# Written-out programs with an own order of stages per engine, and work moved between the engines

## The diff under test

The loops and the slots go. Each engine's program is written out for all 16 groups, with an order of stages of its own, and waits that name the groups on which each stage depends. One bank of PSUM takes both turned tiles of the second part (h1 and p), and the weighted sum gets two banks. ScalarE makes both masks as squares, adj squared for the one-hot and (adj - 1) squared for the mask, with accumulated sums for the test. The second norm moves from VectorE to GpSimd, and the copy of hW with its bias row from TensorE and ScalarE to VectorE. A column of ones in hW makes the weighted sum give the softmax sums too. VectorE forms `steep` of four graphs in one instruction. x has six tiles, and the result is written over x1, which has eight. The first tile of x is loaded in two halves, the filler products after the first nine are gone, and the score weights are loaded by ScalarE's queue. The diff, cut to its core:

```diff
-RING = 4
+X_RING = 6
+ADJ_RING = 4
+Y_RING = 8
+
+ONES = D
+STEEP = D + 1
+HW_COLS = D + 2
...
         b_hg = bank("b_hg", 1024)
+        b_pv = bank("b_pv", 1024)
         b_e = bank("b_e")
-        b_pT = bank("b_pT")
-        b_h1 = bank("b_h1")
+        b_turn = bank("b_turn")
         b_v = bank("b_v")
         b_agg = bank("b_agg")
-        b_pv = bank("b_pv")
...
-        def mask(pool, S, j, g):
-            if has(j, g):
-                r = g % 2
-                wait(pool, S, "scores", lin(j, g, plus=-1))
-                apart(pool, j, passed)
-                pool.tensor_scalar(masked[r][:, :], adj[g % RING][:, :], 0.0, None, ALU.is_equal)\
-                    .then_inc(S["masked"], 1)
...
-        def one_hot(pool, S, j, g):
-            if has(j, g):
-                r = g % 2
-                pool.wait_ge(S["adj_in"][g % RING], dma_round(j, g))
-                wait(pool, S, "agg", lin(j, g, plus=-1))
-                apart(pool, j, passed)
-                pool.tensor_scalar(onehot[r][:, :], adj[g % RING][:, :], 1.0, None, ALU.is_equal)\
-                    .then_inc(S["onehot"], 1)
...
-        def count_plain(act, S, j, g):
-            if has(j, g):
-                act.wait_ge(S["adj_in"][g % RING], dma_round(j, g))
-                wait(act, S, "counted", lin(j, g))
-                col = lin(j, g)
-                at = counted[:, col:col + 1] if isinstance(col, int) else counted[:, bass.ds(col, 1)]
-                nc.scalar.activation(counted_out[:, :], adj[g % RING][:, :], ACT.Square, bias=minus_half[:, 0:1],
-                                     accum_out=at).then_inc(S["counted"], 1)
...
-        def hw_to_sbuf(act, S, j, g):
-            if has(j, g):
-                r = g % 2
-                act.wait_ge(S["hw"], lin(j, g, plus=1))
-                wait(act, S, "pv", lin(j, g, plus=-1))
-                wait(act, S, "logits", lin(j, g, PER, -PER))
-                nc.scalar.activation(hW[r][:, :, :], hg_view[:, :, 0:D + 1], ACT.Copy).then_inc(S["hwS"], 1)
...
-        def pool_slot(pool, S, j, c):
-            mask(pool, S, j, c)
-            one_hot(pool, S, j, c + 1)
-            inverse_deviation(pool, S, j, c + 2, 0)
-            inverse_deviation(pool, S, j, c, 1)
-            if not is_last(j, c - 3):
-                add_attention(pool, S, j, c - 3)
...
+        def second_deviation(pool, S, g):
+            r = g % 2
+            pool.wait_ge(S["stats1"], g + 1)
+            wait(pool, S["xn1"], g - 1)
+            pool.tensor_scalar(neg_mean[r][:, :], mv[1][r][:, :, 0], -1.0, 0.0, ALU.mult, ALU.add)
+            pool.tensor_scalar(var_eps[1][r][:, :], mv[1][r][:, :, 1], EPS, 1.0, ALU.add, ALU.mult).then_inc(S["var_eps1"], 1)
+            pool.wait_ge(S["var_eps1"], g + 1)
+            pool.tensor_tensor(rstd[1][r][:, :], var_eps[1][r][:, :], minus_half[:, :], ALU.pow).then_inc(S["rstd1"], 1)
...
+        def second_norm(pool, S, g):
+            r = g % 2
+            pool.wait_ge(S["rstd1"], g + 1)
+            wait(pool, S["h1_turned"], g - 1)
+            for b in range(PER):
+                ins = pool.tensor_scalar(graph(xn1[r], b), graph(x1[g % Y_RING], b), neg_mean[r][:, b:b + 1],
+                                         rstd[1][r][:, b:b + 1], ALU.add, ALU.mult)
+            ins.then_inc(S["xn1"], 1)
...
+        def add_attention(pool, S, g):
+            r = g % Y_RING
+            pool.wait_ge(S["att"], g + 1)
+            pool.tensor_tensor(x1[r][:, :], att[g % 2][:, :], x1[r][:, :], ALU.add).then_inc(S["y"], 1)
...
+        def relu_second(act, S, g):
+            act.wait_ge(S["h1_turned"], g + 1)
+            wait(act, S["scores"], g - 1)
+            wait(act, S["hw"], g - 1)
+            nc.scalar.activation(h1T[g % 2][:, :], b_turn[:, :], ACT.Relu).then_inc(S["h1T"], 1)
...
+        def one_hot(act, S, g, exact):
+            act.wait_ge(S["adj_in"][g % ADJ_RING], 16 * (g // ADJ_RING + 1))
+            wait(act, S["agg"], g - 1)
...
+            else:
+                nc.scalar.activation(onehot[g % 2][:, :], adj[g % ADJ_RING][:, :], ACT.Square,
+                                     accum_out=squares[:, 0, g:g + 1]).then_inc(S["onehot"], 1)
...
+        def mask(act, S, g, exact):
+            act.wait_ge(S["adj_in"][g % ADJ_RING], 16 * (g // ADJ_RING + 1))
+            wait(act, S["scores"], g - 1)
...
+            else:
+                nc.scalar.activation(masked[g % 2][:, :], adj[g % ADJ_RING][:, :], ACT.Square, bias=minus_one[:, 0:1],
+                                     accum_out=squares[:, 1, g:g + 1]).then_inc(S["masked"], 1)
...
+        def exponentials(act, S, g):
+            r = g % 2
+            wait(act, S["p_turned"], g - 1)
+            for b in range(PER):
+                act.wait_ge(S["logits"], PER * g + b + 1)
+                ins = nc.scalar.activation(graph(p[r], b), graph(logits[r], b), ACT.Exp, bias=neg_max[r][:, b:b + 1],
+                                           scale=-1.0)
+            ins.then_inc(S["p"], 1)
...
+        def residual(dve, S, g, more):
+            r = g % Y_RING
+            dve.wait_ge(S["agg"], g + 1)
+            wait(dve, S["y_out"][r], 16 * (g // Y_RING))
+            if more is None:
+                nc.vector.scalar_tensor_tensor(x1[r][:, :], b_agg[:, :], 0.0, x[g % X_RING][:, :], ALU.max, ALU.add)\
+                    .then_inc(S["x1"], 1)
...
+        def hw_to_sbuf(dve, S, g):
+            dve.wait_ge(S["hw"], g + 1)
+            wait(dve, S["pv"], g - 1)
+            nc.vector.tensor_tensor(hW[g % 2][:, :, :], hg_view[:, :, 0:HW_COLS],
+                                    hw_row[:, :].unsqueeze(1).to_broadcast([128, PER, HW_COLS]), ALU.add)\
+                .then_inc(S["hwS"], 1)
...
+        def scores_to_logits(dve, S, g):
+            r = g % 2
+            dve.wait_ge(S["hwS"], g + 1)
+            dve.wait_ge(S["scores"], g + 1)
+            nc.vector.scalar_tensor_tensor(by_graph(steep), by_graph(b_e), SLOPE - 1.0,
+                                           hW[r][:, :, STEEP:STEEP + 1].to_broadcast([128, PER, D]), ALU.mult, ALU.max)\
+                .then_inc(S["steep"], 1)
+            wait(dve, S["p"], g - 1)
+            dve.wait_ge(S["steep"], g + 1)
+            for b in range(PER):
+                nc.vector.tensor_tensor_reduce(graph(logits[r], b), graph(b_e, b), graph(steep, b), -1.0, 3.0e38,
+                                               ALU.add, ALU.min, neg_max[r][:, b:b + 1]).then_inc(S["logits"], 1)
...
+        def invert_sums(dve, S, g):
+            dve.wait_ge(S["pv"], g + 1)
+            wait(dve, S["att"], g - 1)
+            nc.vector.reciprocal(rinv[g % 2][:, :], pv_view[:, :, ONES]).then_inc(S["rinv"], 1)
...
+        def pool_program(pool, S):
...
+            first_deviation(pool, S, 10)
+            second_deviation(pool, S, 7)
+            second_norm(pool, S, 7)
+            add_attention(pool, S, 4)
+            first_deviation(pool, S, 11)
...
+            second_norm(pool, S, 15)
+            add_attention(pool, S, 12)
+            add_attention(pool, S, 13)
+            add_attention(pool, S, 14)
...
+        def scalar_program(act, S, first):
+            one_hot(act, S, 0, exact=not first)
+            one_hot(act, S, 1, exact=not first)
+            relu_first(act, S, 0)
+            mask(act, S, 0, exact=not first)
+            if first:
+                fold_queries_keys(act)
+            mask(act, S, 1, exact=not first)
+            gate_tanh(act, S, 0)
+            if first:
...
+            gate_tanh(act, S, 8)
+            pT_to_sbuf(act, S, 4)
+            mask(act, S, 7, exact=not first)
+            relu_first(act, S, 9)
+            exponentials(act, S, 5)
+            attention(act, S, 4)
+            v_to_sbuf(act, S, 6)
+            pT_to_sbuf(act, S, 5)
+            one_hot(act, S, 10, exact=not first)
+            gate_tanh(act, S, 9)
...
+            exponentials(act, S, 15)
+            attention(act, S, 14)
+            pT_to_sbuf(act, S, 15)
+            attention(act, S, 15)
...
+        def vector_program(dve, S, first, more=None):
...
+            first_statistics(dve, S, 10)
+            residual(dve, S, 7, more)
+            second_statistics(dve, S, 7)
+            gated_values(dve, S, 8)
+            first_norm(dve, S, 10)
+            scores_to_logits(dve, S, 5)
+            invert_sums(dve, S, 4)
+            hw_to_sbuf(dve, S, 6)
+            first_statistics(dve, S, 11)
...
+            hw_to_sbuf(dve, S, 15)
+            if first:
+                flag_all(dve)
+            scores_to_logits(dve, S, 15)
+            invert_sums(dve, S, 14)
+            invert_sums(dve, S, 15)
+            add_last_attention(dve, S)
...
+        def turn_second(pe, S, g, after):
+            pe.wait_ge(S["xn1"], g + 1)
+            wait(pe, S["h1T"], g)
+            wait(pe, S["pT"], after)
+            turn(b_turn, xn1[g % 2]).then_inc(S["h1_turned"], 1)
...
+        def turn_p(pe, S, g, after):
+            pe.wait_ge(S["p"], g + 1)
```

(108 more changed lines are left out.)

1230 lines of the change are left out of this document (760 added, 470 removed).

## The program it belongs to

```python
h = maximum(layernorm(x), 0)
hw = h @ W_loop.T;  g = hw @ Wg_loop.T
x = x + relu((adj.T == 1) @ ((hw + b_loop) * sigmoid(g + bg_loop)))

h = maximum(layernorm(x), 0)
hW = h @ W_w.T + W_b
q = hW @ Q_w.T + Q_b;  k = hW @ K_w.T + K_b
e = q @ k.T / sqrt(128)
e = where(e >= 0, e, 0.2 * e)
e = where(adj == 0, -1e9, e)
x = x + relu(softmax(e) @ hW)
```

## The kernel as it stood

| quantity | before |
|---|---|
| median of three runs | 173.53 us (172.78 to 176.03) |
| the profiled execution: time, span | 172.25 us, 170.5 us |
| TensorE matmul busy | 149.2 us, 88% |
| TensorE weight load busy | 122.9 us, 72% |
| VectorE busy | 137.3 us, 81% |
| ScalarE busy | 113.6 us, 67% |
| GpSimd busy | 109.9 us, 64% |
| chain that ended last | TensorE 40%, VectorE 33%, issue 13%, ScalarE 4% |

### Its profile

How to read it: one execution, slowest core, us unless ns; L and a number is a source line. 1 busy time by engine, 2 the same in 40 slices (tenths; PEclk the granted TensorE clock), 3 DMA queues, 4 the chain that set the end, 5 groups by cost and what they waited for, 6 DMA issues and landing times.

```text
span 170.5 us, 3947 instructions
## 1 busy us (share of the span) xinstructions
PE 149.2 (88%) x973; PEld 122.9 (72%) x988; DVE 137.3 (81%) x639; ACT 113.6 (67%) x339; POOL 109.9 (64%) x122
## 2 busy tenths in 40 slices
PE   6667949799999999999999999999999999968830
PEld 2335837688888887888888787878888889756620
DVE  0687896989898989898989898999999967664520
ACT  3123294757878687777878786878787878658460
POOL 3348686566595959595969687877777748162020
PEclk9999999999999999999999999999999999999995
DMA  3890205040332324041324142424202020103013
GB/s 90 242 281 3 62 25 166 0 124 1 101 90 74 113 64 126 29 141 33 113 67 131 45 123 61 123 62 123 62 0 62 0 62 4 57 18 109 0 37 103
DMA packets 26962, 13.31 MB, mean 78 GB/s; under 512 B 1344, under 2 KB 26944, under 8 KB 26944
## 3 DMA queue, kind: packets, MB, share of 16 engines
q1 hardware_dynamic: 26512, 12.92, 26.2%
q10 hardware_dynamic: 432, 0.20, 0.4%
HBM read 8.91 MB, written 4.19 MB: 77 GB/s over the span
## 4 chain that ended last, share of the span: by engine, by line
PE 40%; DVE 33%; issue 13%; ACT 4%; DMA 3%; POOL 3%; DVEq 1%; ACTq 0%; SPq 0%; POOLq 0%
DVE pool_of_tiles L477 14%; PE b_agg L655 8%; PE b_h L603 6%; DVE bn L467 5%; PE b_e L690 4%; PE b_pT L603 4%; DVE steep L509 4%; PE b_hg L623 4%; PE b_v L665 4%; PE b_hg L677 4%; DVE logits L514 3%; DMA pool_of_tiles<-in_x 3%; DVE mv L472 2%; POOL rstd L334 2%; DVE neg_max L514 2%
## 5 line engine op out<-in xcount | busy, mean ns | idle before, releaser
L477 DVE TENSOR_SCALAR pool_of_tiles<-pool_of_tiles,mv,rstd 128x128 f32<-128x128 f32 x128 | 42.4, 442 | 3.4 <-POOL rstd L334 3.4
L334 POOL TENSOR_TENSOR rstd<-var_eps,minus_half 128x4 f32<-128x4 f32 x32 | 33.5, 1047 | 2.7
L427 ACT ACTIVATE p<-logits,neg_max 128x128 f32<-128x128 f32 x64 | 25.4, 397 | 13.4 <-DVE neg_max L514 13.4
L331 POOL TENSOR_SCALAR var_eps<-mv 128x4 f32<-128x4 f32 x32 | 8.5, 266 | 39.5 <-DVE mv L472 39.5
L623 PE MATMUL b_hg<-w_hg,pool_of_tiles 128*128 128x256 f32 x128 | 32.8, 379 | 0.0
L467 DVE BATCH_NORM_STATS2 bn<-pool_of_tiles 128x6 f32<-128x128 f32 x128 | 27.7, 277 | 5.9 <-DMA pool_of_tiles<-in_x 5.8
L623 PEld LDWEIGHTS b_hg<-w_hg,pool_of_tiles 128*128 128x128 f32 x128 | 24.2, 189 | 4.4
L324 POOL TENSOR_TENSOR pool_of_tiles<-att,pool_of_tiles 128x512 f32<-128x512 f32 x15 | 19.1, 1272 | 10.0 <-ACT att L377 10.0
L509 DVE TENSOR_SCALAR steep<-b_e,hW 128x128 f32<-128x128 f32 x64 | 20.8, 346 | 5.2 <-PE b_e L690 4.7
L305 POOL TENSOR_SCALAR masked<-adj 128x512 bf16<-128x512 int32 x16 | 24.2, 1510 | 0.9 <-PE b_e L690 0.9
L315 POOL TENSOR_SCALAR onehot<-adj 128x512 f32<-128x512 int32 x16 | 23.8, 1489 | 1.3
(11 more groups left out here) (102 smaller groups left out, 251.9 us busy)
## 6 DMA issues: line engine op xcount, KB each, us to landing
pool_of_tiles<-in_x SPq DMA_DIRECT2D x16, 256.0 KB, 2.9
adj<-in_adj SPq DMA_DIRECT2D x16, 256.0 KB, 3.2
out<-pool_of_tiles SPq DMA_DIRECT2D x15, 256.0 KB, 2.3
out<-pool_of_tiles SPq DMA_DIRECT2D x2, 128.0 KB, 3.3
rows<-in_L_gnn_b_loop ACTq DMA_DIRECT2D x1, 64.0 KB, 3.2
rows<-in_L_gnn_bg_loop ACTq DMA_DIRECT2D x1, 64.0 KB, 4.0
W_loop<-in_L_gnn_W_loop SPq DMA_DIRECT2D x1, 64.0 KB, 3.8
rows<-in_L_gnn_W_b ACTq DMA_DIRECT2D x1, 64.0 KB, 4.7
```

Of the source, the lines that this page charges most:

```text
L334: pool.tensor_tensor(rstd[k][:, :], var_eps[k][:, :], minus_half[:, :], ALU.pow)\
L427: ins = nc.scalar.activation(graph(p[r], b), graph(logits[r], b), ACT.Exp, bias=neg_max[r][:, b:b + 1], scale=-1.0, accum_out=p_sum[r][:, ...
L477: ins = nc.vector.tensor_scalar(graph(tile_out, b), graph(tile, b), mv[k][:, b, 0:1], rstd[k][:, b:b + 1], ALU.subtract, ALU.mult)
```

## A guess before measuring

The prediction took TensorE to set the pace in the middle and latency to limit the end, with gaps at the start. Its terms summed as 173.5 - 5 - 2 - 5.5 + 1 = 162 us, range 152 to 171 us.

## On the chip

The changed kernel takes 157.91 us (median of five, 157.67 to 159.64) against 173.31 us: a ratio of 0.917, with a 95% interval from 0.912 to 0.921, or 15.4 us less. Executions of one kernel come in a faster and a slower state; every ratio here compares the fast ones alone, and every median is that of all executions.

The account below looks back on a forecast made before the run.

Parts of the forecast that it names:

- TensorE sets the pace, all else lies off the path: Middle of the run: TensorE, busy 24.3 of 25 us, sets the pace; only its 5 us saving lies on the path.
- The bias products: hW step on TensorE: dropping 32 bf16 products, 0.11 us between starts, plus issue gaps before weight loads, saves 5 us.
- Slack on VectorE: Middle of the run: more slack on VectorE removes part of TensorE's 3% of waits, worth 2 us.
- The ends: Start and end of the run: stages of several groups overlapping in an order written for them give back 5.5 us of latency.
- The last group's norm on GpSimd: End of the run: normalisation on GpSimd costs about 1 us more than four times 0.44 us on VectorE.
- The way in which it could have been slower: Shared h1/p bank and fixed orders make TensorE wait 1.0 us a group, no latency gained: about 182 us; slower: 0.08.

## Review

### Why the prediction was right or wrong

The forecast was 162 us, in a range from 152 to 171; 157.9 us were measured against 173.3. The direction and the range held. The mechanism held only in part.

**The main cause.** In the changed kernel TensorE never waits in the middle, and its own work sets the pace, 8.11 us a group of four graphs; in the kernel before a group took about 8.78 us, because the two engines waited for each other: over the whole of its trace TensorE's products stood idle 8.2 us for VectorE's norms, and VectorE 9.5 us for TensorE's relational sums and scores. In the changed kernel TensorE's products wait 1.3 us in all for VectorE. Putting the 32 bf16 bias products back into the changed kernel raised the period from 8.11 to 8.33 us, exactly their own cost; taking them out of the old kernel, with its loops written out, left it at 8.39 to 8.40 us. It takes both halves of the change to get there. With only the second norm put back on VectorE the changed kernel took 170.5 us, 0.997 of the kernel before on the same chip. With the changed kernel's work in the old slot order it took 189 us, and 176 us after a wait behind ScalarE's exponentials was removed: slower than before, with less work on every engine. The 13 periods from 34 to 146 us add up to 113 us in the kernel before and would be 105.4 us at 8.11 us each: some 7.5 us. The rest of the 15.4 us lies at the start and the end, where TensorE went without real work for 25.6 us before (13.6 and 12.0) and 19.7 us after (10.3 and 9.4).

**"TensorE sets the pace, all else lies off the path" was the step that failed.** TensorE's work alone was not the limit in the middle: 0.22 us a group less of it gave no shorter period. VectorE's work was on the path too, 33% of the chain that ended last against TensorE's 40%. The prediction read TensorE's lead from 24.3 us busy in 25. But that busy time hides short waits, and VectorE, at 23.5 us, stood idle only 0.48 us in a slot, 0.30 us of it between its own statistics. The Trainium skill, "Perfetto Trace Analysis", section "Identifying the Most-Contended Engine", says that the busy share of the matmuls is not a good measure of how close TensorE is to its roofline, and takes the busy share of the weight loads, beside the rate of useful work, in its place. The traces agree: 25.00 us of products in 25 both with the old order and less work (weight loads 21.49 us) and after the change (22.22 us). In the kernel before the weight loads stood at 21.00 us, below VectorE's 23.5 us. That VectorE was a limit of just the same height is not shown: in the old order, written out, relieving VectorE by 0.8 us a group gave 0.988 of the kernel before, dropping the products 0.987, both 0.966, but these times come from different sessions and the periods in their traces don't follow them.

**The bias products: 5 us forecast, 3.5 us measured** (0.22 us of period in 16 groups; the medians differ by 2.8 us, from two sessions). The term held twice 0.11 us a group, which is what each product costs on TensorE (8.33 against 8.11 us), and 1.5 us for issue gaps before the weight loads. Those gaps don't cost time: 5.3 us of them stood ahead of the hW loads, and in the changed kernel 4.7 us stand ahead of those of the relational sum while TensorE never waits. And the 3.5 us are only worth something once TensorE is the limit; in the old order, alone, they were worth nothing that could be measured (0.987 against 0.990).

**Slack on VectorE, 2 us forecast.** Mis-sized, and not only VectorE's: idle time of TensorE in the middle fell from 4.7 to 0.3 us, 4.4 us. The prediction left out the loops. Written out alone, the old kernel has 1.9 us of that idle time left and runs at 8.39 us a group in place of about 8.78, since VectorE no longer waits 0.15 us twice in each group between its statistics; yet only 1% (0.1 to 1.9%) comes off the time. The 8.39 us are not firm either: the same written-out order ran at 8.63 to 8.92 us in the traces of two kernels that had less work for VectorE. How much of the rest is VectorE's lighter load, and how much its norm running clear of GpSimd's masks, which the change moves to ScalarE, no run tells apart.

**The ends, 5.5 us forecast.** The size was about right: 3.3 us at the start and 2.6 us at the end, 5.9 us. That the overlapping stages brought it was not tested: no run took the halved first tile, the filler products or the loads of the weights by themselves. For the end there is a hint: with the same moved work in slot order (the 176 us kernel) TensorE went without real work for 12.5 us from 150 us on, as in the kernel before.

**The last group's norm on GpSimd, 1 us of cost forecast.** It didn't cost that: it took 1.75 us there (138.02 to 139.77 us), and the four instructions on VectorE had taken 2.06 us at the end of the kernel before, where they began 0.06 us after the start of an addition of 1.27 us on GpSimd. The mean of 442 ns was not that of the place.

So part of the good number is luck: the bias products were credited with 1.5 us too much, the slack with 2.4 us too little, and the last norm was charged with 1 us that it didn't cost.

**The way in which it could have been slower** was named as 182 us, by the shared bank and fixed orders. Both are real and both were avoided: in the slot order the turn of p waited for ScalarE to empty the shared bank, at 8.69 us a group, and the changed kernel's own order leaves 0.3 us of idle time from 25 to 140 us.

**Open.** How the gain splits between the second norm's place in VectorE's queue and its slowing by GpSimd. In the traces of the old order the period grew with the norm (1.25 us with 8.39, 1.57 us with 8.63), which is one execution each. When the second norm was put ahead of the logits there, the kernel took 203.9 us, because the norm then met GpSimd's addition and ScalarE's tanh stood behind late exponentials; so no run broke the chain from norm to norm and left the rest alone.

### What to carry to other kernels

When two engines both look 95% busy, add or take a little work on each before you call one the limit: here 0.22 us a group less on TensorE gave nothing in the old order, and 0.22 us more cost 0.22 us in the new one. Look for a chain of waits that comes back to itself from group to group, and for the step in it that stands in a queue behind work of another group; less load in an order that doesn't fit it can even be slower. Treat a move of work between engines and the order of each queue as one change, and time them together.

### What the runs showed of the hardware

VectorE's norm (fp32 from SBUF to SBUF, two scalars a row) is slowed by GpSimd. Four instructions took 1.08 us while GpSimd worked on 128x4 tiles, 1.25 to 1.74 us with its 128x512 masks beside them, 2.06 us when they met its 128x512 addition (the end of the kernel before), and 2.35 to 2.76 us when the masks followed that addition; one beside the addition took 1.28 us for the addition's 1.26 us. The Trainium skill, "SBUF — State Buffer", section "SBUF: two separate sides", says that VectorE, in a two-port mode or with two SBUF inputs, and GpSimd share a pair of ports under an exclusive lock, and that the one that starts first keeps it for its whole instruction while the other is blocked. The trace agrees for the addition; beside the mask it doesn't, since four norm instructions needed 1.63 us and the mask alone 1.51 us, from nearly the same start. Nor was VectorE's norm slowed much where it ran for 0.76 us beside GpSimd's norm in the changed kernel, on the same shape (1.11 us after 1.08 us):

```profile
82.20 1.89 POOL L335 TENSOR_SCALAR pool_of_tiles<-pool_of_tiles,neg_mean,rstd 128x128 f32<-128x128 f32 x4
...
83.33 1.11 DVE L683 TENSOR_SCALAR pool_of_tiles<-pool_of_tiles,mv,rstd 128x128 f32<-128x128 f32 x4
```

TensorE's clock was granted at half speed (0.50, the 1.2 GHz level) from 10 to 15 us in the profiled execution of the changed kernel:

```profile
5.00:10.00 5.00, 1.32 (x6) 0.59 (x6) 2.66 (x10) 1.71 (x7) 1.21 (x2) 0.90 0.92 247
10.00:15.00 5.00, 5.00 (x17) 3.89 (x18) 4.29 (x25) 3.36 (x11) 1.93 (x4) 0.50 1.11 299
```

For the changed kernel with the bias products back the profile gives full speed in the same window:

```profile
10.00:15.00 5.00, 5.00 (x20) 4.08 (x20) 4.25 (x25) 3.36 (x11) 2.04 (x4) 1.00 1.10 295
```

Its products say otherwise. The same product in that kernel, in the changed kernel and in the kernel before:

```profile
10.06 0.42 PE L1019 MATMUL b_pv<-ident,Q_w 128*128 128x128 f32 x1
...
10.18 0.42 PE L1014 MATMUL b_pv<-ident,Q_w 128*128 128x128 f32 x1
...
11.47 0.27 PE L1034 MATMUL b_pv<-ident,Q_w 128*128 128x128 f32 x1
```

It took 0.42 us as in the changed kernel at half speed; a bias product of the gates took 0.63 us at 12.50 us and 0.38 us at 14.25 us. So the 1.00 early in an execution doesn't show full speed, and the durations of known products are the check.

With the lower clock the first group's gate step took 3.32 us (from 13.04 to 16.36 us, without its first bias product), and at full clock the kernel before took 1.94 us for it (from 12.51 to 14.45 us). The old kernel, written out and with all its filler products, also fell, to 0.57 in the same window, and the old kernel in its loops had the short durations there. So the fillers that the change drops did not secure the clock.
